# A graph layer on one core: the loads of x go from Pool's DMA queue to SyncE's

## The diff under test

The x loads of the first four groups are issued by SyncE, two ahead of the weights and two behind them, and no longer by Pool. In the loop, SyncE issues the x load of five groups ahead behind the edge loads of four groups ahead, with the same three waits that Pool had for it. Pool keeps the copy of x, the addition and the stores. The general path is changed in the same way.

```diff
--- before.py
+++ after.py
@@ -328,6 +328,11 @@
             with nc.allow_non_contiguous_dma("one first dst of each run"):
                 sp.dma_start(next_i[0:DST_PARTS - 1, :], dst_runs[1:DST_PARTS, 0:1]).then_inc(s_next, 16)
 
+            def load_first_x(g):
+                sp.dma_start(x_in[:, g, :], x_rows[g * P:(g + 1) * P, :]).then_inc(s_x[g], 16)
+
+            load_first_x(0)
+            load_first_x(1)
             for tile, src in ((w1[:, 0, :], w1_dram[0:P, :]), (w1[:, 1, :], w1_dram[P:2 * P, :]),
                               (w2s[:, :], w2), (w3s[:, :], w3)):
                 sp.dma_start(tile, src).then_inc(s_weights, 16)
@@ -336,6 +341,9 @@
                     sp.dma_start(tile[:, :], src.rearrange("(p o) -> p o", o=1)).then_inc(s_weights, 16)
             for tile, src in ((b3_all, b3), (gamma_all, gamma), (beta_all, beta)):
                 sp.dma_start(tile[:, :], bass.AP(src.tensor, 0, [[0, P], [1, P]])).then_inc(s_weights, 16)
+            for g in range(2, X_BUFS):
+                load_first_x(g)
+
             def is_hoisted(t):
                 return isinstance(t.g, int) and t.g < EDGE_BUFS
 
@@ -355,6 +363,17 @@
                 wait_count(sp, s_aggps, t.g - EDGE_BUFS + 1)
                 load_windows(t)
 
+            def load_x(t):
+
+                if not there(t) or is_preloaded(t):
+                    return
+                wait_count(sp, s_hat, t.g - t.depth(X_BUFS) + 1)
+                wait_count(sp, s_hat_act, t.g - t.depth(X_BUFS) + 1)
+                wait_count(sp, s_keep, t.g - t.depth(X_BUFS) + 1)
+                row = LAST_BASE // ROWS if is_last(t) else t.g * P
+                sp.dma_start(x_in[:, t.ring(X_BUFS), :], x_rows[bass.ds(row, P), :]) \
+                    .then_inc(s_x[t.ring(X_BUFS)], 16)
+
             sp.wait_ge(s_ix, IX_STARTS[0])
             for g in range(EDGE_BUFS):
                 load_windows(Turn(g))
@@ -362,6 +381,7 @@
             def fast():
                 def turn(at):
                     load_edges(at(LOAD_E_AHEAD))
+                    load_x(at(LOAD_X_AHEAD))
                     if is_last(at(-2)):
                         sp.wait_ge(s_out, LAST + 1)
                         store_result(sp, at(-2), s_last_stored)
@@ -374,6 +394,7 @@
                     sp.wait_ge(s_e[b], 16 * WINS)
 
                 def turn(t):
+                    load_x(t)
                     with sp.Fori(0, GEN_BATCHES // GEN_EDGE_BUFS) as k:
                         for b in range(GEN_EDGE_BUFS):
 
@@ -402,9 +423,6 @@
                       base=LAST_BASE + WIDE * wide,
                       channel_multiplier=0, allow_small_or_imprecise_dtypes=True).then_inc(s_iota, 1)
 
-            for g in range(X_BUFS):
-                pool.dma_start(x_in[:, g, :], x_rows[g * P:(g + 1) * P, :]).then_inc(s_x[g], 16)
-
             pool.memset(ident[:, :], 0.0).then_inc(s_ident0, 1)
             pool.wait_ge(s_ident0, 1)
             pool.affine_select(out=ident[:, :], in_=ident[:, :], compare_op=ALU.not_equal, fill=1.0,
@@ -426,22 +444,6 @@
                 pool.wait_ge(s_win[k], 16)
             pool.wait_ge(s_weights, 16 * WEIGHT_LOADS)
 
-            def wait_for_slot(t):
-
-                if not there(t) or is_preloaded(t):
-                    return
-                wait_count(pool, s_hat, t.g - t.depth(X_BUFS) + 1)
-                wait_count(pool, s_hat_act, t.g - t.depth(X_BUFS) + 1)
-                wait_count(pool, s_keep, t.g - t.depth(X_BUFS) + 1)
-
-            def load_x(t):
-
-                if not there(t) or is_preloaded(t):
-                    return
-                row = LAST_BASE // ROWS if is_last(t) else t.g * P
-                pool.dma_start(x_in[:, t.ring(X_BUFS), :], x_rows[bass.ds(row, P), :]) \
-                    .then_inc(s_x[t.ring(X_BUFS)], 16)
-
             def wait_for_scaling(t):
 
                 if not there(t):
@@ -470,8 +472,6 @@
 
             def fast():
                 def turn(at):
-                    wait_for_slot(at(LOAD_X_AHEAD))
-                    load_x(at(LOAD_X_AHEAD))
                     wait_for_scaling(at(2))
                     keep_x(at(3))
                     if not is_last(at(-2)):
@@ -482,7 +482,6 @@
 
             def general():
                 def turn(t):
-                    load_x(t)
                     keep_x(t)
                     add_and_store(t)
                 general_turns(pool, turn)
```

## What the kernel has to compute

```python
def reference(x, src, dst, edge_attr, W1, b1, W2, b2, W3, b3, ln_gamma, ln_beta):   # x: 50000 x 128, edges: 50000 x 128
    h0 = maximum(layernorm(x), 0.0)
    agg = segment_sum(edge_attr, dst, num_segments=50000)      # dst is sorted
    h = concatenate([h0, agg], axis=-1)
    h = relu(h @ W1 + b1)
    h = relu(h @ W2 + b2)
    h = h @ W3 + b3
    return x + layer_norm(h) * ln_gamma + ln_beta
```

## The kernel as it stood

| | before |
|---|---|
| time, median of 3 runs | 529.97 us (529.09 to 530.06) |
| the profiled execution | 529.55 us, span 528.0 us |
| TensorE matmul busy | 497.5 us (94%) |
| VectorE busy | 494.1 us (94%) |
| ScalarE busy | 486.6 us (92%) |
| Pool busy | 360.5 us (68%) |
| edge loads, SyncE's queue | 588 of 64 KB, median 2.7 us from issue to landing |
| stores of the result, Pool's queue | 97 of 256 KB, median 2.6 us |
| two x loads in mid-run, issued by Pool | start at 249.83 and 254.79 us |

### Profiler output for the unedited kernel

One profiled execution on the slowest core, in us unless ns is written; L12 is line 12 of the kernel. 1 busy time (PEld: TensorE's weight loads), 2 busy tenths in 40 slices (PEclk: granted clock), 3 DMA queues, 4 the chain that ended last, 5 costly groups with the idle time before them and its releaser, 6 DMA issues.

```text
span 528.0 us, 14155 instructions
## 1 busy us (share of the span) xinstructions
PE 497.5 (94%) x3184; PEld 414.3 (78%) x3185; DVE 494.1 (94%) x2013; ACT 486.6 (92%) x1675; POOL 360.5 (68%) x408
## 2 busy tenths in 40 slices
PE   3599999999999999999999999999999999999980
PEld 2478888888888888888888877888888888888860
DVE  5899999999999999999999999999999999999951
ACT  2279999999999999999999999999999999999980
POOL 5547777777777777777777767777777777777541
PEclk9999999999999999999999999999999999999995
DMA  4456666666665665665656756666666666656211
GB/s 130 113 147 193 192 186 197 198 183 180 195 186 185 192 186 183 197 188 176 197 173 189 199 172 180 190 188 184 191 186 184 187 193 183 189 183 189 92 61 37
DMA packets 102173, 91.81 MB, mean 174 GB/s; under 512 B 13160, under 2 KB 89445, under 8 KB 102084
## 3 DMA queue, kind: packets, MB, share of 16 engines
q0 software_dynamic: 15760, 51.43, 30.1%
q1 hardware_dynamic: 86324, 39.41, 26.8%
HBM read 65.19 MB, written 25.60 MB: 172 GB/s over the span
## 4 chain that ended last, share of the span: by engine, by line
ACT 39%; PE 39%; issue 15%; DVE 3%; POOL 1%; ACTq 1%; DVEq 0%; POOLq 0%
ACT squares L575 13%; PE agg_ps L992 11%; ACT x_hat L524 8%; PE h_ps L1015 7%; PE y_ps L1025 6%; ACT x_hi L536 6%; PE h_ps L1005 4%; PE x_ps L978 4%; PE h_ps L1006 4%; ACT y_ps L567 4%; PE h_ps L1007 4%; ACT std L515 3%; ACT h L558 2%; ACT h L551 2%; ACT agg_hi L544 1%
## 5 line engine op out<-in xcount | busy, mean ns | idle before, releaser
L457 POOL TENSOR_TENSOR x_keep<-x_in,beta_all 128x512 f32<-128x512 f32 x98 | 124.9, 1275 | 102.5 <-DVE neg_mean L776 99.5
L992 PE MATMUL agg_ps<-one_hot,edges 128*128 128x88 f32 (+1 forms) x1176 | 144.8, 273 | 0.0
L1025 PEld LDWEIGHTS y_ps<-w3c,h 128*128 128x128 f32 x784 | 102.5, 191 | 48.5 <-issue 46.2
L992 PEld LDWEIGHTS agg_ps<-one_hot,edges 128*128 128x128 f32 x1176 | 140.3, 193 | 0.3 <-DVE one_hot L810 0.2
L287 POOL TENSOR_TENSOR result<-result,x_keep 128x512 f32<-128x512 f32 x97 | 123.4, 1272 | 10.4 <-DVE result L829 7.7
L829 DVE SCALAR_TENSOR_TENSOR result<-y_ps,rstd,gamma_all 128x128 f32<-128x128 f32 x392 | 110.4, 344 | 0.1
L1025 PE MATMUL y_ps<-w3c,h 128*128 128x128 f32 x784 | 103.4, 275 | 1.4 <-ACT y_ps L567 1.4
L1015 PE MATMUL h_ps<-h,w2s 128*128 128x512 f32 x196 | 104.2, 613 | 0.1
L575 ACT ACTIVATE squares<-y_ps 128x128 f32<-128x128 f32 x392 | 102.9, 290 | 0.0
L575 ACT ACTIVATION_READ_ACCUMULATOR squares<-y_ps 128x1 f32 x392 | 87.7, 224 | 0.0
L524 ACT ACTIVATE x_hat<-x_in,neg_mean,rstd 128x128 f32<-128x128 f32 x196 | 85.6, 490 | 0.0
(11 more groups left out here) (108 smaller groups left out, 732.9 us busy)
## 6 DMA issues: line engine op xcount, KB each, us to landing
edges<-in_edge_attr_dram SPq DMA_DIRECT2D x588, 64.0 KB, 2.7
x_in<-in_x_dram POOLq DMA_DIRECT2D x98, 256.0 KB, 4.1
out_dram<-result POOLq DMA_DIRECT2D x97, 256.0 KB, 2.6
dst_i<-in_dst_dram SPq DMA_DIRECT2D x1, 195.3 KB
out_dram<-result SPq DMA_DIRECT2D x1, 168.0 KB
w<-in_L_gnn_W_dram SPq DMA_DIRECT2D x2, 64.0 KB, 2.3
dst_win<-in_dst_dram,row_i POOLq DMA_INDIRECT x5, 2.6
w2s<-in_L_gnn_W_dram SPq DMA_DIRECT2D x1, 64.0 KB, 2.5
```

Source lines behind the costliest of these rows:

```text
L457: pool.tensor_tensor(kept(t), x_in[:, t.ring(X_BUFS), :].rearrange("p (r f) -> p r f", r=ROWS), beta_all[:, :].unsqueeze(1).to_broadcast([ ...
L992: last = pe.matmul(sums[:, :, q:q + n], edges[:, t.ring(EDGE_BUFS), w, :], hots[:, w, :, 0:n], start=True, stop=True)
L1025: last = pe.matmul(y[:, r * P:(r + 1) * P], h2[:, t.ring(PAIR), r * P:(r + 1) * P], w3c[:, :], start=False, stop=(r == ROWS - 1), skip_gro ...
```

## Measured

New time over old: 1.0206, so slower.

The changed kernel takes 541.0 us (538.95 to 541.66, 4 runs) against 529.83 us of the kernel before on the same occasion: a ratio of 1.0206, 95% interval 1.0182 to 1.023. It is slower by 11.2 us, 2.1%. The profiled execution took 538.95 us, with a span of 537.3 us; it is the shortest of the four, 9.4 us above the profiled one of the kernel before, and what follows is read from it.

A forecast was written before the change was run, and what follows sets the result against it. Three engines were taken to bound the middle together, the chain being 39% ScalarE and 39% TensorE. 530.0 plus 2.3 and 1.7 us, for losses at the start and in the loop, gave 534.0 us, 8 times in 10 between 529.3 and 547.0.

The forecast's parts named there:

- That Pool gains nothing by losing the x issues: Middle of the run: Pool holds 1% of the chain, so freeing it of one issue per group gains almost nothing.
- What an x load takes from SyncE, and what SyncE had to spare: SyncE's queue from 100 to 400 us: an x load of about 0.51 us uses up 0.54 us of waiting a group.
- The start: First loads: x of group 4, behind four hoisted edge groups, lands 1.6 us late; 1.6 to 3 us lost.
- the loss per group in the loop: SyncE's queue ends near the 4.94 us period: 0 to 0.1 us lost in some 90 groups, likeliest 0.02.
- delays absorbed so far may come through: SyncE's queue in the loop, near the period of 4.94 us per group: each delay on it may come through; no separate size.
- The forecast's way to a faster kernel, 529.0 us: x lands sooner than 4.1 us, SyncE keeps slack, VectorE saves a microsecond: 529.0 us; chance of faster 0.08.

## Afterwards

### Why the prediction saw the direction and missed the size

The prediction said 534.0 us, 8 times in 10 between 529.3 and 547.0, and slower with a chance of 0.68; 541.0 us lies in that range, but the loss is 11.2 us where 4.0 were forecast.

**The main cause.** The change gives SyncE one more DMA issue per group, and SyncE has no time for it. Over groups 20 to 69 its turn had 4.16 us of own work and, on average, 0.24 us of DMA issues held up, in a period of 4.94 us; with the x load that became 4.67 and 0.34. The sum, 5.01 us and 0.05 between turns, is over the period, so from group 4 to about group 70 SyncE ran almost without a pause and set the pace, and in the profiled execution VectorE waited 11.2 us for x. Shortening SyncE's turn alone, by reading the edge starts of two groups in one register load, brought 529.72 us against 529.79 us of the kernel before, with every x load still on SyncE's queue and behind the same edge loads.

**That Pool gains nothing by losing the x issues: right.** Pool was 1% of the chain that ended last. Its busy time fell from 360.5 to 306.7 us and the time did not fall with it: in the run with the shorter turn, where SyncE no longer holds anything up, it is that of the kernel before.

**What an x load takes from SyncE, and what SyncE had to spare: right in size, but not all of either.** The forecast was about 0.51 us against 0.54. Measured were 0.50 us of own work against a pause of 0.57, of which 0.05 remain even when SyncE waits for nothing.

**The start: a little too dear.** The forecast had x of group 4 land 1.6 us late, behind the edge loads of the first four groups, and a loss of up to 3 us. The timeline of the changed kernel at the start (start us, us, instruction, idle time before it):

```profile
29.42 0.33 SPq L356 DMA_DIRECT2D edges<-in_edge_attr_dram  x1
30.66 0.34 SPq L374 DMA_DIRECT2D x_in<-in_x_dram  x1
...
33.38 0.87 DVE L751 BATCH_NORM_STATS2 stats<-x_in 128x6 f32<-128x128 f32 x4 [1.46 <-DMA x_in<-in_x_dram]
...
38.32 0.87 DVE L751 BATCH_NORM_STATS2 stats<-x_in 128x6 f32<-128x128 f32 x4 [1.22 <-DMA x_in<-in_x_dram]
```

x of group 4 was issued at 30.66, behind those edge loads, 0.9 us later than forecast, but landed in about 2.7 us and not in 4.1. VectorE read group 4 at 33.38 where it had read it at 32.27, and group 5 at 38.32 against 37.10: 1.1 and 1.2 us late, the second not on top of the first.

**The step that failed: the loss per group in the loop.** The prediction set 0.51 us for an x load against 0.54 us to spare, and gave the remainder 0.02 us per group, 1.7 us in all. Of VectorE's 11.2 us of waiting, 8.5 lie behind the start, 0.09 us per group; over groups 20 to 69 the turn is 5.06 us, 0.11 over the period. The 0.51 us is the price of an issue that nothing holds up. Some DMA issues on SyncE take 1 to 2.4 us instead of 0.33, and the x issues get their share of this on top: over groups 20 to 69 the edge issues are held up as before, 0.22 us a turn against 0.24, and the x issues add 0.11. So an x load took about 0.6 us, and the spare time was 0.52. Here is an x issue held up, and VectorE's next wait for x:

```profile
319.04 1.94 SPq L374 DMA_DIRECT2D x_in<-in_x_dram  x1
...
323.51 0.87 DVE L751 BATCH_NORM_STATS2 stats<-x_in 128x6 f32<-128x128 f32 x4 [0.39 <-DMA x_in<-in_x_dram]
```

The prediction also said that delays absorbed so far may come through, and this they did. The kernel before had 28 issues of over 0.45 us, together 20 us above the usual 0.33, the longest of 2.39 us. They cost nothing as long as SyncE could catch up in the next turns, with x loaded by Pool 9.4 us ahead of its use. Two rows of the timeline before, a held-up issue and the next:

```profile
250.90 1.78 SPq L348 DMA_DIRECT2D edges<-in_edge_attr_dram  x1
252.87 0.34 SPq L348 DMA_DIRECT2D edges<-in_edge_attr_dram  x1
```

In the changed kernel x is issued last in the turn, for the groups up to the 63rd mostly 2.3 to 3.4 us ahead of its use (from the end of the issue), where issue and landing take 3.0, and such a delay goes through to VectorE. One of them in the changed kernel's timeline, SyncE and VectorE:

```profile
297.67 2.35 SPq L356 DMA_DIRECT2D edges<-in_edge_attr_dram  x1
300.13 0.37 SPq L374 DMA_DIRECT2D x_in<-in_x_dram  x1
...
303.04 0.87 DVE L751 BATCH_NORM_STATS2 stats<-x_in 128x6 f32<-128x128 f32 x4 [0.94 <-DMA x_in<-in_x_dram]
```

The sixth edge load is held up for 2.35 us, x follows at 300.13, lands 2.9 us later, and VectorE has stood still for 0.94 us. The counterpart is in the same trace: from 375 to 465 us no issue took more than 0.74 us, and the waits view has no wait of VectorE for x there, with all x loads on SyncE.

**What speaks against a cost of each load.** With the odd groups' x back on Pool, VectorE waited 1.3 us, not half of 11.2; with a fifth buffer of x it did not wait for x up to 160 us, and then the lead was used up (532.73 us). Both fit a queue that lies just over the period and a stock of lead; neither fits a wait that every x load brings with it.

**The forecast's way to a faster kernel, 529.0 us, came true in one of its premises alone.** It had x land sooner than in 4.1 us, SyncE keep a little slack, and VectorE save a microsecond without Pool's x issues. x did land sooner, in 3.0 us, but SyncE kept no slack; and where it was given slack, in the run at 529.72 us, no microsecond was saved.

### What to carry to other kernels

A queue that only issues DMAs is an engine with a turn of its own: add up its issues and register reads per turn, put beside them the mean of what holds its issues up, and compare the sum with the period before it is given one more load. Price the new issue with its own share of the delays, too: here 0.50 us became about 0.6, and 5.06 us in a period of 4.94 cost 2.1%. When the sum comes this near to the period, delays that were absorbed come through, above all to the load that is issued last in the turn. It may be cheaper to take work off that queue (a register read for two groups) than to take back the load.

### What the runs showed of the hardware

The long DMA issues of SyncE fall together with packets of the queue q8, which the profile calls instruction. By the packet records the kernels before and after have 29 of these packets each, 16 KB in size and 0.9 to 2.6 us long. All 19 issues of over 0.8 us in the changed kernel, and all 15 in the kernel before, begin between 0.8 us after the start of such a packet and 0.1 us ahead of it. The DMA view of the changed kernel from 297.5 to 299.9 us, within the held-up issue above (queue, kind: packets, MB, share):

```profile
q8 instruction: 1, 0.02, 4.9%
```

That packet took 1.9 us, and the issue ended 0.4 us behind it. Not every packet goes with one: in the changed kernel 7 of the 26 that moved while loads were still issued held up none for so long. Nor has every long issue a packet: with a fifth buffer of x, two of 26, of 0.86 and 0.96 us, lie over 6 us from the next start of one. That the packet causes the delay is read from this coincidence alone; no run took the packets away.

The Trainium skill, on its page "Runtime: NRT & Kernel Launch", section "Instruction fetch mechanics", says that an engine's instruction memory is refilled in blocks of 16 KiB and that the cost of a block is mostly hidden. The size agrees with the 16 KB packets of these traces; if they are what holds the issues up, the cost is hidden for the kernel before, where the held-up issues cost no time, and not for the changed kernel. The Trainium skill, on its page "DMA: Bandwidth & Descriptors", section "Queues, rings and completion order", says that a DMA engine changes between queues only at the end of a packet. A long packet that keeps an engine which the issue needs as well would look like this, but which engine moved the packet is not in these records, so this stays a guess.
